# Two transformer layers on one core: an order of stages for each engine, the logarithm straight from PSUM, and the smallest distances spread by matmuls instead of a trip through DRAM

## The chip, the cores and the metric

The kernel runs on one core of a Trainium2 chip. The metric is the device time of one execution in microseconds (us); three executions of the kernel before gave 1302.82, 1306.47 and 1308.28 us.

## What is computed

The input is 16 items of 250 tokens with 256 features. The reference, cut to the steps that matter here:

```python
h = tok(x)                                   # causal filter of 32 taps, then two 256x256 projections: 251 tokens
h = h + attn0(layernorm(h))                  # "f": 16 heads of 16, causal, every 4th key masked, softmax
h = h + ffn0(layernorm(h))                   # 256 -> 1024 -> 256, hidden layer and weights rounded to 8-bit floats
h = h + attn1(layernorm(h))                  # "g": 16 heads, softmax over minus a distance:
    d2   = maximum(q2[:, None] + k2[None, :] - 2.0 * q @ k.T, 1e-12)
    attn = softmax(-sqrt(d2), axis=-1)
h = h + moe(layernorm(h))                    # 8 experts with shared weights, best expert by gate, 100 places each
```

A softmax is unchanged when the same number is taken from a whole row, so the kernel takes each query's smallest distance from its row before the exponential.

## The kernel before, in words

**Stages.** The work of an item is cut into some 90 named stages (`tok_s`, `f_t`, `g_b3`, ...). A letter f or g ahead of the name is the first or the second attention; `ff_` is the feed-forward layer. A stage is what all engines do for one result: TensorE (PE) computes it into PSUM, and VectorE (DVE) or ScalarE (ACT) read it.

- `tok_s`, `tok_h`: the filter and its projection. `f_y`, `f_t`, `f_z`, `f_t2` (and `g_`): normalisation on DVE and transposition on PE.
- `f_qk`, `f_w`, `f_o`, `f_u`, `f_n`: projections and transpositions of the attention. Queries and keys are split into a high and a low half-precision part, and the DMA queue of SyncE (SP) stacks the parts along the partitions in `Q` and `K`, so that one matmul of 128 rows gives a head's scores.
- `f_a0` to `f_a5`: scores with queries on the partitions, from which DVE takes each row's maximum (L1120, L1124). `f_m`: the maxima are transposed and sent as one more row into `Q`. `f_b0` to `f_b7`: scores again, two heads at a time and keys on the partitions, and ACT's exponential (L677). `f_v0` to `f_v3`: times the values (L769).
- The second attention: `g_a0` to `g_a7`, row minima on DVE (L1130); `g_m` and `g_near`: their root and transposition (L663, L665, L875, L669); `g_b`: squared distances with keys on the partitions (PE L900), clamped by DVE from PSUM into `gpr` (L1142), logarithm on ACT (L688); `g_d`: exponential of half the logarithm on ACT (L691), then GpSimd (POOL) subtracts the row's smallest distance (L592); `g_e`: exponential of its negative (L694); `g_v`: times the values.
- The row minima have to stand on all 128 partitions for that subtraction. SP writes them to a scratch tensor in DRAM (L500), waits for it, and reads it back with every partition reading the same rows (`nearb`, two DMAs of 512 KB, L506).

**Turns.** `PARTS` cuts the stages into three lags: in turn t the loop works on the first part of item t, the second of item t-1 and the third of item t-2. Turns 0 and 1 and the two after item 15 hold what then exists; turns 2 to 15 are a hardware loop. One list, `ORDER`, gives the sequence of the stages within a turn, and **every engine and SP's queue follow that one list**.

**PSUM.** Two pairs of banks (`pair`) hold scores, three single banks (`bank`) hold general results, one holds attention times values. Each pool hands its tiles out in turn. A result's count is kept per bank (`filled`), and `emptied` gives the readers that PE waits for before it writes a bank again. A `g_b` pair is free once DVE's clamp has read it.

Of the kernel before, what the change touches and what calls it, by code (L numbers as in the profile page):

```python
# [91 lines left out]
def stages(turn):  # L92

    return [s for s in ORDER if turn == "loop" or 0 <= turn - PART[s] < B]


def sequence(turn, stage, it):

    return Count(-PART[stage], 1, it) if turn == "loop" else Count(turn - PART[stage])

GENERAL = {"tok_s": 1, "tok_h": 1, "f_t": 1, "f_qk": 2, "f_w": 1, "f_m": 1, "f_n": 2, "f_u": 1, "f_o": 1,
           "f_t2": 1, "ff_a0": 1, "ff_a1": 1, "ff_a2": 1, "ff_a3": 1, "ff_b": 1,
           "g_t": 1, "g_qk": 2, "g_w": 1, "g_sq": 1, "g_near": 1, "g_n": 2, "g_u": 1, "g_o": 1, "g_t2": 1,
           "moe": 2, "count": 1}
SCORES = {**{f"f_a{n}": 1 for n in range(6)}, **{f"f_b{n}": 1 for n in range(8)},
          **{f"g_a{n}": 1 for n in range(8)}, **{f"g_b{n}": 1 for n in range(8)}}
# [33 lines left out]
class Banks:  # L142

    def __init__(self, tiles, full, uses):
        self.tiles, self.full, self.readers = tiles, full, {}
        self.place, self.users = {}, {}
        for turn in TURNS:
            users = self.users[turn] = [[] for _ in tiles]  # L150
# [1107 lines left out]
```

## Time and profile before

| | |
|---|---|
| median of 3 runs | 1306.47 us (1302.82 to 1308.28) |
| profiled execution | span 1301.2 us from first to last instruction; this span is the time of its own that the profile gives |
| PE, DVE, ACT, POOL busy | 80%, 63%, 57%, 28% of the span |
| mean granted TensorE clock | 0.94 of full speed |

A span of the profile starts with the first instruction and ends with the last; what lies around it is in the runs' times and not in the span. The profile is one execution; in it an engine's idle time is put down to what ended it. PE's busy time counts the pipelined end of a matmul that follows nothing, so it is a little more than the time between starts.

### The profile page before, as it was taken

Reading aid. Unit: us, or ns where it says so; the run is one execution under the profiler, and the core shown is the slowest. Engines: PE = TensorE matmul, PEld = TensorE weight load, DVE = VectorE, ACT = ScalarE, POOL = GpSimd, SP = SyncE. Lnnn points to the kernel's source line nnn. Section 1 sums busy time; section 2 is a strip of 40 time slices with the busy share of each in tenths; the row PEclk is TensorE's granted clock in tenths of the full one; section 3 lists DMA queues with packets and bytes.
Section 4 is the critical chain, followed back from the end, with each engine's and each line's share of the span. In section 5 each row is a group of like instructions: output and inputs, shape, how many; then the busy total and the mean of one; then the engine's idle time right before and its main releaser. Section 6 shows DMA issues by size and latency. Waiting matters only on the chain.

```text
span 1301.2 us, 23901 instructions
## 1 busy us (share of the span) xinstructions
PE 1044.6 (80%) x8284; PEld 775.9 (60%) x8284; DVE 819.6 (63%) x1679; ACT 740.2 (57%) x1265; POOL 364.7 (28%) x223
## 2 busy tenths in 40 slices
PE   3587797888979788887979798897979888896645
PEld 2366575666757566666757566665757566664422
DVE  2424757757676766767685775767585776766452
ACT  0042574847657474847657474856757484856461
POOL 5001231514223141513224051422323151423240
PEclk9788999999999999999999999999999999998965
DMA  4311122222222122322122212323112222320210
GB/s 142 84 29 28 47 36 43 43 41 57 30 64 28 50 24 41 57 41 57 25 64 30 53 24 41 57 37 62 25 49 32 39 51 41 57 32 35 30 37 8
DMA packets 51552, 57.60 MB, mean 44 GB/s; under 512 B 7698, under 2 KB 47180, under 8 KB 51532
## 3 DMA queue, kind: packets, MB, share of 16 engines
q1 hardware_dynamic: 51532, 57.34, 22.7%
q8 instruction: 12, 0.20, 0.1%
q14 instruction: 8, 0.07, 0.0%
HBM read 27.06 MB, written 4.24 MB: 24 GB/s over the span
## 4 chain that ended last, share of the span: by engine, by line
PE 54%; DVE 17%; DMA 9%; issue 8%; ACT 8%; SPq 3%; DVEq 0%; ACTq 0%
PE bank L741 12%; PE bank L945 8%; PE bank L769 7%; DMA xs<-in_x 5%; DVE gpr L1142 4%; DVE g_ext L1130 3%; DMA f_K<-f_kl 3%; PE bank L749 3%; PE bank L967 3%; PE pair L848 2%; PE bank L957 2%; PE bank L787 2%; PE pair L887 2%; ACT gpr L691 2%; ACT gpr L688 1%
## 5 line engine op out<-in xcount | busy, mean ns | idle before, releaser
L592 POOL TENSOR_TENSOR gpr<-gpr,nearb 128x1024 f32<-128x1024 f32 x128 | 270.2, 2133 | 454.9 <-DMA nearb<-near_scratch 319.1
L1142 DVE TENSOR_SCALAR gpr<-pair 128x1024 f32<-128x1024 f32 x128 | 151.4, 1216 | 67.4 <-PE pair L900 54.2
L1130 DVE TENSOR_REDUCE g_ext<-pair 128x4 f32<-128x1004 f32 x128 | 145.2, 1196 | 51.9 <-PE pair L862 51.7
L945 PE MATMUL bank<-f_yt,w 128*128 128x256 f32 x512 | 140.0, 423 | 5.2 <-ACT f_yt L707 5.2
L688 ACT ACTIVATE gpr<-gpr 128x1024 f32<-128x1024 f32 x128 | 134.3, 1051 | 13.8 <-DVE gpr L1142 12.9
L691 ACT ACTIVATE gpr<-gpr 128x1024 f32<-128x1024 f32 x128 | 132.8, 1051 | 0.5
L694 ACT ACTIVATE gpr<-gpr 128x1024 f32<-128x1024 f32 x128 | 131.1, 1053 | 0.0
L677 ACT ACTIVATE fpr<-pair 128x768 f32<-128x768 f32 x128 | 98.4, 812 | 35.8 <-PE pair L890 35.3
L945 PEld LDWEIGHTS bank<-f_yt,w 128*128 128x128 f32 x512 | 102.3, 210 | 23.9 <-DVE f_kl L1096 8.4
L862 PE MATMUL pair<-g_K,g_Q 128*128 128x256 f16 x512 | 80.9, 295 | 28.9 <-DVE g_ext L1130 27.7
L1124 DVE TENSOR_REDUCE f_ext<-pair 128x4 f32<-128x1024 f32 x64 | 75.4, 1219 | 27.0 <-PE pair L849 27.0
L769 PE MATMUL bank<-gpr,g_V 128*32 128x256 f32 (+1 forms) x1024 | 73.0, 405 | 16.4 <-ACT gpr L694 6.5
L900 PE MATMUL pair<-g_Q,g_K 128*128 128x256 f16 x512 | 76.7, 279 | 9.0 <-DVE gpr L1142 8.4
L862 PEld LDWEIGHTS pair<-g_K,g_Q 128*128 128x128 f16 x512 | 47.0, 105 | 57.8 <-DVE g_ext L1130 43.6
L1096 DVE SCALAR_TENSOR_TENSOR g_ql<-bank,col,g_qh 128x256 f16<-128x256 f32 x32 | 14.0, 480 | 97.3 <-ACT sq L651 97.3
L887 PE MATMUL pair<-f_Q,f_K 128*128 128x256 f16 x256 | 70.5, 275 | 2.8 <-DMA f_Q<-nm 2.4
L582 POOL TENSOR_TENSOR sq<-g_kh,g_kl 128x512 f32<-128x512 f16 x16 | 18.5, 1156 | 184.0 <-DVE g_kl L1096 184.0
L1120 DVE TENSOR_REDUCE f_ext<-pair 128x8 f32<-128x1024 f32 x32 | 39.2, 1224 | 44.1 <-PE pair L843 44.1
L630 ACT ACTIVATE st_<-bank 128x512 f32<-128x512 f32 x16 | 9.6, 597 | 100.5 <-PE bank L790 100.5
L714 ACT ACTIVATE h<-bank,col 128x256 fp8e4<-128x256 f32 x128 | 51.7, 473 | 25.6 <-PE bank L945 24.8
L900 PEld LDWEIGHTS pair<-g_Q,g_K 128*128 128x128 f16 x512 | 45.6, 99 | 33.2 <-DVE gpr L1142 18.1
L682 ACT ACTIVATE f_pv<-bank 128x256 f32<-128x256 f32 x64 | 24.6, 384 | 62.5 <-PE bank L769 62.5
(194 smaller groups left out, 2293.7 us busy)
## 6 DMA issues: line engine op xcount, KB each, us to landing
nearb<-near_scratch SPq DMA_DIRECT2D x32, 512.0 KB, 4.5
f_Q<-f_qh SPq DMA_DIRECT2D x32, 128.0 KB, 3.6
f_K<-f_kh SPq DMA_DIRECT2D x32, 128.0 KB, 4.4
g_Q<-g_qh SPq DMA_DIRECT2D x32, 128.0 KB, 3.6
g_K<-g_kh SPq DMA_DIRECT2D x32, 128.0 KB, 4.1
xs<-in_x SPq DMA_DIRECT2D x16, 128.0 KB
f_Q<-f_ql SPq DMA_DIRECT2D x16, 128.0 KB, 5.6
f_K<-f_kl SPq DMA_DIRECT2D x16, 128.0 KB, 5.8
```

What stands on the lines that cost most here:

```text
L592: po.tensor_tensor(t, t, nearb[:, h:h + 2, None, :].to_broadcast([P, 2, 2, TP]), ALU.subtract).then_inc(g_shift.sem, 1)
L677: ac.activation(fpr[:, h % NPF:h % NPF + 2, :], bank[:, :, 0:384], ACT.Exp, scale=HD ** -0.5).then_inc(sf.pr.sem, 1)
L688: ac.activation(slots, slots, ACT.Ln).then_inc(g_log.sem, 1)
L691: ac.activation(slots, slots, ACT.Exp, scale=0.5).then_inc(g_dist.sem, 1)
L694: ac.activation(slots, slots, ACT.Exp, scale=-1.0).then_inc(sg.pr.sem, 1)
L741: mm = pe.matmul(dst[:, n * TP:(n + 1) * TP], lhs[:, m, n * P:(n + 1) * P], rhs[:, m, :], start=(m == 0), stop=(m == 1))
L769: mm = pe.matmul(*args, start=(m == 0), stop=(m == 1), tile_position=(0, 32 * c), skip_group_check=True)
L862: mm = pe.matmul(bank[:, k, n * TP:(n + 1) * TP], g.Q[:, h, n * P:(n + 1) * P], g.K[:, h, :], start=True, stop=True)
L900: mm = pe.matmul(bank[:, k, n * TP:(n + 1) * TP], g.K[:, h, n * P:(n + 1) * P], g.Q[:, h, :], start=True, stop=True)
L945: mm = pe.matmul(bank[:, n * TP:(n + 1) * TP], w1[:, m, (2 * k + n) * P:(2 * k + n + 1) * P], f.yt2[:, m, :], start=(m == 0), stop=(m == 1))
L1130: ve.tensor_reduce(g.ext[:, :, h:h + 2].rearrange("p k h -> p h k"), bank[:].rearrange("p h (k t) -> p h k t", k=2)[:, :, :, 0:T], AX.X, A ...
L1142: ve.tensor_scalar(gpr[:, h % NPG:h % NPG + 2, :], bank[:], GUARD, None, ALU.max).then_inc(g_cl.sem, 1)
```

## The change

1. **An order per engine.** `PARTS` and `ORDER` give way to `PLAN`: for SP, POOL, ACT, PE and DVE a list of (stage, lag) of its own. The largest lag is 3 in place of 2, so there are three turns before the loop and three after it, and the loop runs 13 times. Results are counted per kind of result (`result`, 34 new semaphores; four go), no longer per bank.
2. **Logarithm from PSUM.** The clamp L1142 goes; ACT reads the pair itself. Layout: the two heads of a pair now stand beside each other for the same half of the keys.
3. **Smallest distances by matmul.** New stages `g_c0` to `g_c7` on PE: `head_row` holds, for each head, a 128x128 matrix whose row of that head is ones; times `near16` it writes the head's smallest distances into all partitions of a general bank. DVE then clamps and subtracts in one operation (`g_d`), reading `gpr` and that bank. `nearb`, the DRAM scratch, its three DMAs and POOL's subtraction go.
4. **First attention.** The row of maxima moves to row 96, and the first scores multiply rows 0 to 95 only, so the DMA that reset that row goes; the masked fourth key is now left out by DVE's access pattern (3 of 4 columns).

```diff
-ORDER = ["f_v3", "g_a4", "g_a5", "tok_s", "g_a6", "g_a7", "g_m", "tok_h", "g_near", "g_b0", "f_n", "g_d0",
...
+PLAN = {
+    "sync": [("f_ql", 1), ("f_kl", 1), ("f_m", 1), ("tok_x", 0), ("g_q", 2), ("g_k", 2), ("g_ql", 2),
...
+    "vector": [("g_a4", 3), ("f_y", 1), ("g_a5", 3), ("g_w", 3), ("f_o", 2), ("g_a6", 3), ("g_a7", 3), ("g_m", 3),
+               ("f_z", 2), ("f_q", 1), ("f_k", 1), ("g_d0", 3), ("g_d1", 3), ("g_d2", 3), ("g_d3", 3),
...
-            **{(f"g_a{n}", 0): (g_ext, n + 1) for n in range(8)}, **{(f"g_b{n}", 0): (g_cl, n + 1) for n in range(8)}}
+            **{f"g_a{n}": (g_ext, n + 1) for n in range(8)}, **{f"g_b{n}": (g_log, n + 1) for n in range(8)}}
...
+            step(po.affine_select(out=head_row[:], in_=head_row[:], compare_op=ALU.not_equal, fill=1.0, base=0,
+                                  pattern=[[-1, NH], [0, P]], channel_multiplier=1))
...
-                        ac.activation(slots, slots, ACT.Ln).then_inc(g_log.sem, 1)
+                        ac.activation(slots, sco.bank(stage)[:].rearrange("p k t -> p (k t)"), ACT.Ln).then_inc(g_log.sem, 1)
...
+                if stage.startswith("g_c"):
+                    pe.wait_ge(g_n16.sem, g_n16.at(b))
+                    bank_free(gen, turn, stage, it)
+                    for k in range(2):
+                        mm = pe.matmul(gen.bank(stage)[:, k * TP:(k + 1) * TP], head_row[:, 2 * int(stage[3:]) + k, :], near16[:, :],
+                                       start=True, stop=True)
+                    mm.then_inc(result(stage)[0].sem, 1)
...
-                    po.tensor_tensor(t, t, nearb[:, h:h + 2, None, :].to_broadcast([P, 2, 2, TP]),
-                                     ALU.subtract).then_inc(g_shift.sem, 1)
...
-                    ve.tensor_scalar(gpr[:, h % NPG:h % NPG + 2, :], bank[:], GUARD, None, ALU.max).then_inc(g_cl.sem, 1)
...
+                    ve.scalar_tensor_tensor(t, t, CLOSEST, shift[:, None, :].to_broadcast([P, 2, 2 * TP]),
+                                            ALU.max, ALU.subtract).then_inc(g_shift.sem, 1)
...
-                        ve.tensor_reduce(f.ext[:, 0, h:h + 8], bank[:].rearrange("p c (h k) -> p (c h) k", h=4),
-                                         AX.X, ALU.max).then_inc(f_ext.sem, 1)
+                        ve.tensor_reduce(f.ext[:, 0, h:h + 8], bank.rearrange("p (a s c) -> p a s c", a=8, c=4)[:, :, :, 0:3],
+                                         AX.XY, ALU.max).then_inc(f_ext.sem, 1)
```

Three places show how the order moves. **First, SP's queue at the start of a turn of the loop.** Before (the last stage of a turn writes `out`, and the first of the next one loads `xs`; then come the scratch trip and the first attention's stacking):

```order
L467 ISA
L467 DMA xs<-in_x 128x256
L468 ISA
L468 DMA xs<-in_x 122x256
L498 ISA
L500 DMA near_scratch<-near 16x256
L503 ISA
L506 DMA nearb<-near_scratch 128x2048 x2
L472 REGISTER_ALU
L474 DMA f_Q<-lead 1x16x256
L447 ISA
L450 DMA f_Q<-f_qh 16x8x512 x2
```

Now:

```order
L495 DMA f_Q<-f_ql 16x8x512
L497 REGISTER_ALU
L499 DMA f_K<-f_kl 16x8x512
L501 REGISTER_ALU
L503 DMA f_Q<-nm 1x16x256
L473 ISA
L473 DMA xs<-in_x 128x256
L474 ISA
L474 DMA xs<-in_x 122x256
```

`xs` now stands behind the row of maxima, ahead of the second attention's stacking, and no longer behind `out`; the scratch trip is gone.

**Second, PE around the filter `tok_s` (`toep`).** Before, near the start of a turn, between the matmuls for the second attention's minima (`pair<-g_K,g_Q`):

```order
L862 MATMUL pair<-g_K,g_Q 128x256 x4
L857 REGISTER_ALU
L862 MATMUL pair<-g_K,g_Q 128x256 x4
L782 ISA
L784 ISA
L787 MATMUL bank<-toep,xs 128x256
L790 MATMUL bank<-toep,xs 128x128
L787 MATMUL bank<-toep,xs 128x256
L790 MATMUL bank<-toep,xs 128x128
```

Now, near the end of a turn, between the experts (`weg`) and the second attention's first scores:

```order
L942 MATMUL bank<-weg,g_yt 128x264 x4
L776 ISA
L780 MATMUL bank<-toep,xs 128x256
L783 MATMUL bank<-toep,xs 128x128
L780 MATMUL bank<-toep,xs 128x256
L783 MATMUL bank<-toep,xs 128x128
L840 REGISTER_ALU
L771 REGISTER_ALU
L845 MATMUL pair<-g_K,g_Q 128x256 x4
```

The stage `tok_h` that reads the filter's result comes a turn's seam later, so ACT's eviction lies between them.

**Third, DVE behind the first attention's low parts (`f_kl`).** Before, the clamps of the second attention:

```order
L1096 SCALAR_TENSOR_TENSOR f_kl<-bank,col,f_kh 128x256 x2
L1142 TENSOR_SCALAR gpr<-pair 128x1024
L1139 REGISTER_ALU
L1141 REGISTER_ALU
L1142 TENSOR_SCALAR gpr<-pair 128x1024 x2
L1117 REGISTER_ALU
L1120 TENSOR_REDUCE f_ext<-pair 128x8
```

Now, the shifts with the spread distances (`bank`), six of them ahead of the first maxima:

```order
L1061 SCALAR_TENSOR_TENSOR f_kl<-bank,col,f_kh 128x256 x2
L402 REGISTER_ALU
L1117 SCALAR_TENSOR_TENSOR gpr<-gpr,bank 128x1024
L402 REGISTER_ALU
L1117 SCALAR_TENSOR_TENSOR gpr<-gpr,bank 128x1024
L402 REGISTER_ALU
L1117 SCALAR_TENSOR_TENSOR gpr<-gpr,bank 128x1024
L402 REGISTER_ALU
L1117 SCALAR_TENSOR_TENSOR gpr<-gpr,bank 128x1024 x3
L402 REGISTER_ALU
L1084 TENSOR_REDUCE f_ext<-pair 128x8
```

The eight clamps stood all along the first half of a turn; the eight shifts stand together, and PE's, ACT's and DVE's part in them are at three different places of three lists.

## Rows read from the trace of the kernel before

**Rows 1.** The page's first part: busy time and share of each engine.
```profile
PE 1044.6 (80%) x8284; PEld 775.9 (60%) x8284; DVE 819.6 (63%) x1679; ACT 740.2 (57%) x1265; POOL 364.7 (28%) x223
```

**Rows 2.** Timeline of ACT: the filter's eviction for items 2 and 15.
```profile
143.30 0.60 ACT L630 ACTIVATE st_<-bank 128x512 f32<-128x512 f32 x1 [2.33 <-PE bank L790]
1104.06 0.60 ACT L630 ACTIVATE st_<-bank 128x512 f32<-128x512 f32 x1 [4.74 <-PE bank L790]
```

**Rows 3.** Stretches by engine: 13 turns of the loop, the rest, the start.
```profile
core 0: us, PE busy (x) PEld busy (x) DVE busy (x) ACT busy (x) POOL busy (x), PEclk, DMA share, GB/s
143.90:1104.70 960.80, 822.30 (x6724) 617.34 (x6721) 659.64 (x1353) 599.08 (x1027) 281.00 (x156) 0.97 0.23 43
1104.70:1301.20 196.50, 132.92 (x925) 90.52 (x923) 108.45 (x230) 108.23 (x172) 58.77 (x31) 0.83 0.16 33
0.00:143.90 143.90, 89.34 (x639) 68.08 (x640) 51.48 (x98) 32.89 (x66) 24.95 (x36) 0.89 0.28 66
```

**Rows 4.** Stretches by engine: one turn, cut in three; columns as in rows 3.
```profile
577.30:609.00 31.70, 22.03 (x140) 15.75 (x136) 25.93 (x44) 15.23 (x28) 7.57 (x4) 0.95 0.19 60
609.00:632.00 23.00, 21.83 (x203) 16.58 (x204) 15.45 (x25) 18.89 (x29) 11.86 (x6) 1.00 0.23 21
632.00:651.50 19.50, 19.26 (x184) 15.11 (x183) 9.71 (x39) 12.16 (x25) 2.19 (x2) 1.00 0.31 42
```

**Rows 5.** Timeline of PE, first stretch of that turn: start, length, group, idle before.
```profile
577.33 1.05 PE L862 MATMUL pair<-g_K,g_Q 128*128 128x256 f16 x8
...
581.70 0.61 PE L862 MATMUL pair<-g_K,g_Q 128*128 128x256 f16 x4
...
585.38 0.82 PE L787 MATMUL bank<-toep,xs 128*128 128x256 f32 x2 [2.20 <-DMA xs<-in_x]
...
607.59 0.66 PE L749 MATMUL bank<-ident,f_y 128*128 128x128 f32 x4 [1.85 <-DVE f_y L1050]
```

**Rows 6.** Timeline of SP's queue at the same seam.
```profile
579.44 0.38 SPq L467 DMA_DIRECT2D xs<-in_x  x1
```

**Rows 7.** The page's costliest groups: line, out<-in, form, count, busy, mean ns, idle before.
```profile
L592 POOL TENSOR_TENSOR gpr<-gpr,nearb 128x1024 f32<-128x1024 f32 x128 | 270.2, 2133 | 454.9 <-DMA nearb<-near_scratch 319.1
L1142 DVE TENSOR_SCALAR gpr<-pair 128x1024 f32<-128x1024 f32 x128 | 151.4, 1216 | 67.4 <-PE pair L900 54.2
L1124 DVE TENSOR_REDUCE f_ext<-pair 128x4 f32<-128x1024 f32 x64 | 75.4, 1219 | 27.0 <-PE pair L849 27.0
```

**Rows 8.** Groups by line and form: DVE and ACT operations of other sizes.
```profile
L677 ACT ACTIVATE fpr<-pair 128x768 f32<-128x768 f32 x128 | 98.4, 812 | 35.8 <-PE pair L890 35.3
L1208 DVE SCALAR_TENSOR_TENSOR res<-z,s_g,g_hb 128x256 f32<-128x256 f32 x32 | 14.1, 481 | 2.1
L1173 DVE TENSOR_TENSOR z<-bank,row_be 128x256 f32<-128x256 f32 x32 | 13.6, 424 | 32.0 <-PE bank L967 32.0
L1157 DVE TENSOR_TENSOR f_hb<-bank,f_hb 128x512 f32<-128x512 f32 x16 | 11.1, 691 | 6.4 <-PE bank L741 6.4
```

**Rows 9.** Two lines of DVE alone: shortest, median, longest in ns.
```profile
L1043 DVE SCALAR_TENSOR_TENSOR f_inverse<-f_inverse x32: 148/160/2144, 35.5 to 1189.7; 128x2 f32<-128x2 f32 x32
L1045 DVE SCALAR_TENSOR_TENSOR f_inverse<-f_mean_var,f_inverse x32: 160/161/2052, 35.7 to 1191.2; 128x2 f32<-128x2 f32 x32
```

**Rows 10.** Timelines of DVE, POOL and ACT in the last turn.
```profile
1244.38 0.18 DVE L1135 TENSOR_SCALAR g_ext<-g_ext 128x32 f32<-128x32 f32 x1
1252.41 6.31 POOL L592 TENSOR_TENSOR gpr<-gpr,nearb 128x1024 f32<-128x1024 f32 x3 [15.89 <-DMA nearb<-near_scratch]
1270.45 1.99 ACT L694 ACTIVATE gpr<-gpr 128x1024 f32<-128x1024 f32 x2
```

**Rows 11.** Timelines of POOL and SP's queue at the start.
```profile
3.31 0.29 POOL L537 TENSOR_SCALAR_AFFINE_SELECT ident<-ident 128x128 f32<-128x128 f32 x1 [0.23 <-POOL ones L534]
6.21 3.52 POOL L562 MEMSET f_Q<- 128x4096 f16 x1
4.50 0.47 SPq L397 DMA_DIRECT2D sq<-in_tok_Wv  x1
```

More of the change, by code:

```diff
@@ L89 @@
-TURNS = [*range(LAST), "loop", *range(B, B + LAST)]
[L92 to L106, printed above, removed]
@@ new lines, with stages, sequence @@
+LAST = max(lag for plan in PLAN.values() for _, lag in plan)
+LAG = {eng: dict(plan) for eng, plan in PLAN.items()}
+TURNS = [*range(LAST), "loop", *range(B, B + LAST)]
+def stages(eng, turn):
+    return [s for s, lag in PLAN[eng] if turn == "loop" or 0 <= turn - lag < B]
+def sequence(eng, turn, stage, it):
+    return Count(-LAG[eng][stage], 1, it) if turn == "loop" else Count(turn - LAG[eng][stage])
+GENERAL = ["tok_s", "tok_h", "f_t", "f_q", "f_k", "f_w", "f_m", "f_n0", "f_n1", "f_u", "f_o", "f_t2", "ff_a0", "ff_a1",
+           "ff_a2", "ff_a3", "ff_b", "g_t", "g_q", "g_k", "g_w", "g_sq", "g_near", "g_n0", "g_n1", "g_u", "g_o", "g_t2",
+           "moe0", "moe1", "count", *(f"g_c{n}" for n in range(8))]
@@ L142 @@
 class Banks:
[L146 to L150, printed above, removed]
-            results = [(stage, k) for stage in stages(turn) for k in range(uses.get(stage, 0))]
-            for at, result in enumerate(results):
-                self.place[turn, result] = (at % len(tiles), len(users[at % len(tiles)]))
-                users[at % len(tiles)].append(result)
@@ new lines, in users, with bank, emptied @@
+    def users(self, turn, i):
+        return [s for s in stages("tensor", turn) if self.place.get(s) == i]
+    def bank(self, stage):
+        return self.tiles[self.place[stage]]
+    def emptied(self, turn, stage, it):
+        i = self.place[stage]
+        ahead = self.users(turn, i)
+        ahead = ahead[:ahead.index(stage)]
+        if ahead:
+            signal, count = self.readers[ahead[-1]]
+            return [(signal.sem, signal.at(sequence("tensor", turn, ahead[-1], it), count))]
+        for earlier in reversed(TURNS[:TURNS.index(turn)]):
+            if self.users(earlier, i):
+                break
+        else:
+            if turn != "loop":
+                return []
+            earlier = None
@@ L174, in emptied @@
         if turn != "loop":
-            was = sequence(B - 1 if earlier == "loop" else earlier, before[0], None)
-            return [(signal.sem, signal.at(was, count))]
-        own = self.users["loop"][i][-1]
+            was = self.users(earlier, i)[-1]
+            signal, count = self.readers[was]
+            return [(signal.sem, signal.at(sequence("tensor", B - 1 if earlier == "loop" else earlier, was, None), count))]
         waits = {}
-        for was in (own, before):
+        for was in [self.users("loop", i)[-1]] + ([self.users(earlier, i)[-1]] if earlier is not None else []):
@@ L627, in _, with evict @@
+            def evict(stage, b, dst, sig):
+                await_result(ac, stage, b)
+                ac.activation(dst[:].rearrange("p k t -> p (k t)"), gen.bank(stage)[:, :], ACT.Copy).then_inc(sig.sem, 1)
+            for turn, stage, b, it in turns(ac, "scalar"):
+                layer, sig = (f, sf) if stage[0] in "ft" else (g, sg)
                 if stage == "tok_s":
-                    bank, full, result = gen.filled(turn, stage, 0, it)
-                    ac.wait_ge(full, result)
-                    ac.activation(st_[:].rearrange("p k t -> p (k t)"), bank[:, :], ACT.Copy).then_inc(s_sT.sem, 1)
+                    await_read(ac, "tok_h", b)
+                    evict(stage, b, st_, s_sT)
@@ L1099, in _ @@
                 if stage in ("f_w", "g_w"):
[L1100 to L1101 removed]
+                    await_result(ve, stage, b)
                     ve.wait_ge(sig.pv.sem, sig.pv.before(b))
```

704 lines of the change are left out of this document (316 added, 388 removed), and 25 rows, old and new, of tables (ORDER, PARTS, PLAN).

## The prediction

> **What bounds the kernel now.** Read the page's busy times first: no engine is full; TensorE (PE) comes nearest with 80% [rows 1]. So cut the run in time. ACT evicts the filter's result once per item; from item 2 to item 15 that is 1104.06 - 143.30 = 960.8 us for 13 turns, **73.9 us a turn** [rows 2]. In those turns PE is busy 822.3 / 13 = 63.3 us a turn, DVE 50.7, ACT 46.1, POOL 21.6 [rows 3]: PE sets the turn, and 10.6 us of each is PE waiting.
>
> Now cut one turn in three [rows 4]. From the second attention's minima to the feed-forward's start (A), 31.7 us pass with PE busy for 22.0; DVE has the most work there, 25.9. From there to the first attention's maxima (B), 23.0 us hold 21.8 of PE; in the rest (C), 19.5 hold 19.3. **Nearly all of the waiting, 9.7 us, is in A.** The timeline of PE shows how: after the minima's matmuls it stands until 585.38 for `xs`, and at 607.59 for DVE's normalisation [rows 5]. `xs` is late because SP's queue sends it as the first thing of a turn, 579.44, 5.9 us before PE's start on it, behind the end of the turn before [rows 6].
>
> **The change part by part.** The sum is made against the profiled execution's span, 1301.2 us, which lies 5.3 below the runs' median of 1306.5.
>
> *Off PE's path.* POOL's subtraction, 128 of 2133 ns, and its 319 us of waiting for `nearb` [rows 7] go. POOL's 21.6 us a turn are hidden by PE's 63.3, so their price in the loop is what they do to others: two tiny operations of DVE, 0.16 us as a rule, take up to 2.14 us [rows 9] in the turns where POOL is subtracting; in the one I followed, that was the wait for `f_y` at 607.59. The two lines cost DVE about 1.7 us a turn.
> The Trainium skill, SBUF — State Buffer, in its section on the engine ports, says why: an operation of VectorE with two inputs in SBUF and a GpSimd operation that reads SBUF exclude each other for a whole instruction. By that rule the additions that POOL keeps could still hold DVE now and then; by the rows alone all of it goes. The sum would differ by 0 to 1.7 us a turn on DVE, which has slack.
>
> *DVE.* Eight clamps of 1216 ns leave [rows 7]. Eight clamp-and-shift operations come. No row shows one of 1024 elements with three operands; the 256-element one takes 481 ns, and two-tensor operations of 512 and 256 elements take 691 and 424, so 1.04 ns an element [rows 8]: 481 + 768 x 1.04 = 1.28 us. Bounds: 1.22, as the clamp, and 4 x 481 = 1.92. I take 1.28, the slope being the nearest: +0.5 us a turn (0 to +5.6). Six maxima over 3 of 4 columns take 1219 - 256 x 1.04 = 0.95 us if only the columns read count, 1.22 if not: -1.6 us (0 to -1.6). With the 1.7 above, DVE stands at 50.7 + 0.5 - 1.6 - 1.7 = 47.9 us a turn.
>
> *ACT.* The logarithm reads 1024 elements from PSUM. Reading 768 takes 812 ns [rows 8], so 0.81 to 1.08 us, as long as now. What is new is that a pair of banks comes free when ACT has read it, no longer DVE. ACT has 28 us of slack a turn.
>
> *PE.* Sixteen matmuls of 256 columns more. Eight take 1.05 us and four 0.61, so one costs 0.11 [rows 5]: +1.8 us a turn. **PE's floor becomes 63.3 + 1.8 = 65.0 us.**
>
> *The order.* SP sends `xs` right behind the row of maxima, some 18 us of PE's work before `tok_s`, which moves to the turn's end: its wait (2.2 us in the profile's column, some more ahead of it) goes, and so does the eviction's wait, since `tok_h` follows a seam later. In A the clamps leave DVE: 25.9 - 5 x 1.22 - 1.7 = 18.1, plus the counting and one value eviction moved in (about 2.7), 20.8 us against PE's 22.0 - 2.3 (the filter) + 3.1 (`g_w`, `f_v2`, `g_b5`) = 22.8. So A changes its limit from DVE to PE, and its minima for DVE alternate with distances for ACT, which empties the pairs from two sides. In B, DVE rises to 15.5 - 3.6 + 10.2 - 1.6 = 20.5 us against 21.8 + 1.8 - 0.4 = 23.2 of PE and 18.9 of ACT: close, but PE's. C stays PE's, 19.3 + 2.3 - 2.7 = 18.9. The sum of the three is 64.9, again the floor.
> How much waiting is left above it? B and C leave 1.4 us now with all their dependences; A's kind of chain is spread over other work. I take **1.5 us: 66.5 us a turn**. Bounds: 63.0, since busy time counts pipelined ends that vanish when PE doesn't stop; 71.5, if A keeps half of its 9.7 and each shift costs PE 0.2.
>
> *The queues.* SP loses three DMAs of the scratch trip and one row reset a turn. What it newly has behind a wait: the first attention's stacking stands behind `out`, at the seam, as `xs` did; it has the next turn's head to land in. No one waits there if DVE's count is on time.
>
> *Start and end.* 30 more semaphores are set before the first load, which starts at 4.50 us after 63 of them [rows 11]: +2.1. POOL makes `head_row` first: 16 x 0.25 by the selection's length, and half of a 3.52 us memset [rows 11], 6 us, which delays the later weights; of that I put 3 on the path (0 to 6). Of the last turns: in the very last, DVE has the minima at 1244.38, the first subtraction starts at 1252.41, and ACT's last exponential ends at 1272.4 [rows 10]. Without the trip the first shift comes some 3 us behind the minima (root, transposition, eviction, spreading), and ACT has done 10 to 11 of its 24 passes of about 1 us before: -13 (-5 to -16). The turn before it and the second turn lose DVE's stalls and POOL's lag: -5 and -3.
>
> *Sum.* Thirteen turns between evictions and the almost full turn 16: 14 x (66.5 - 73.9) = -103.6. With -13 - 5 - 3 + 2.1 + 3 it is -119.5: a span of 1181.7, and with 5.3 around it **1187 us**. 0.5% (6.5 us) is about what a measurement of this kernel can tell from no change.
>
> **The rivals.**
> *PE at its floor.* If the lists leave PE no wait, 63.0 a turn: 14 x 3.5 = 49 less, 1138. For it: C runs like that now. Against: DVE within 3 us of PE in A and B. Chance 0.14.
> *The spread results hold PE.* Each `g_c` takes a general bank that only DVE's shift frees, and three banks serve everything; PE, in order, stands behind it, and the clock falls where PE stops: 0.95 in A with its waits, 1.00 in B and C [rows 4]. At 71 us a turn: 14 x 4.5 = 63 more, 1250; at 0.95 in B and C as well, 0.05 x 42 = 2 us a turn alone, 1216. Chance 0.16.
> The Trainium skill, TensorE: Matmul & The Clock Gate, in its section on psum-queue depth-cycling, describes that loss: micro-stops between groups while PSUM is cycled make the clock swing. By that rule the time is in this rival's 1216 to 1250; the rows show the clock low only where the stops are microseconds long.
> *Serial shifts, slower than before.* A shift needs PE's spread and ACT's root, and ACT stands in order behind exponentials that need earlier shifts. If the lists let each pair pass through DVE alone, PE waits 1.28 + 0.5 us for each of eight: 14 us above the floor, 79 a turn, 14 x 5 = 71 more than now less 16 at the ends: 1362. It decides from about 74.5 us a turn on, that is 1.2 us of PE's waiting for each shift. Against: six shifts stand in a row on DVE, and the spread for two is written ahead. Chance 0.05.
> *The waiting only moves.* DVE and PE trade places and the turn stays at 73 to 74: within 0.5% apart from the ends, about 1300. Chance 0.05.
>
> **How the numbers follow.** The forecast, 64.5 to 69.5 a turn, has the remaining 0.60. The range reaches from 1130 (62.4 a turn, below the floor's rival) to 1255 (71.4, the upper bound), and leaves out 0.05 below, half of it the unknown ends, and 0.13 above. Faster: 0.60 + 0.14 + 0.16 and a little of the last rival, 0.92; no change 0.03; slower 0.05.
>
> **What would show it.** Right: evictions of the filter 65 to 68 us apart; PE busy over 95% of a turn; no wait of PE for `xs`; no DVE operation of two elements over 0.3 us in the loop's first half; the shift at 1.2 to 1.4 us; A at 22 to 25 us. Wrong: PE's idle time before `g_c` or the groups behind it at over 3 us a turn; ACT's logarithm waiting, with PE waiting for the pair behind it; a shift near 1.9 us; DVE busier than PE.

## The result, and the profile after

The changed kernel takes **1134.18 us** (median of 4 runs, 1130.98 to 1137.54) against 1304.64 beside it (1301.74 to 1308.28): a ratio of **0.868, interval 0.865 to 0.872**, 170 us less. The forecast was 1187, its range 1130 to 1255. The sign and the mechanism (PE's waiting goes, and the turn comes down to PE's own work) were right; the time is that of the first rival, PE at its floor (1138), and lies 4 us above the range's lower end. The profiled execution took 1132.29 us, its span 1130.5.

The page's first part of the changed kernel, then the filter's evictions of items 2 and 15 from ACT's timeline, against [rows 1, 2]:

```profile
PE 1022.4 (90%) x8540; PEld 782.5 (69%) x8540; DVE 764.1 (68%) x1679; ACT 728.6 (64%) x1265; POOL 98.8 (9%) x98
```
```profile
134.44 0.59 ACT L613 ACTIVATE st_<-bank 128x512 f32<-128x512 f32 x1
950.28 0.59 ACT L613 ACTIVATE st_<-bank 128x512 f32<-128x512 f32 x1
```

Thirteen turns take 815.8 us: **62.76 us a turn**, where they took 73.9. The evictions no longer wait for PE: the filter's result is there before ACT comes to it. From item 3 on all evictions are 62.7 us apart; before, the distances went from 72.7 to 74.9.

The stretches by engine, as in [rows 3], and then one turn cut in three, at the feed-forward's start (593.5) and within the first attention's maxima (612.4), so at other places than in [rows 4] (columns as there):

```profile
134.40:950.30 815.90, 803.84 (x6931) 623.41 (x6930) 610.65 (x1350) 588.57 (x1029) 60.57 (x51) 1.00 0.17 34
950.30:1130.50 180.20, 138.40 (x1003) 97.60 (x1001) 110.72 (x240) 107.11 (x174) 9.49 (x8) 0.88 0.11 20
0.00:134.40 134.40, 80.19 (x610) 61.47 (x611) 42.72 (x90) 32.91 (x65) 28.70 (x39) 0.92 0.30 71
...
575.00:593.50 18.50, 17.77 (x113) 14.18 (x114) 17.32 (x40) 12.57 (x23) 1.29 (x1) 1.00 0.13 35
593.50:612.40 18.90, 18.90 (x175) 14.50 (x174) 15.09 (x19) 17.87 (x28) 1.27 (x1) 1.00 0.13 21
612.40:637.70 25.30, 25.16 (x250) 19.29 (x248) 14.60 (x49) 14.81 (x31) 2.19 (x2) 1.00 0.24 43
```

PE is busy 803.84 of 815.90 us, 98.5%, at a granted clock of 1.00 (0.97 before). The 9.7 us of waiting of stretch A in [rows 4] are down to 0.7 in the first piece, and the two others leave 0.14. DVE (47.0 us a turn) and ACT (45.3) lie beside PE, POOL has 4.7.

PE's timeline at the seam and the spread, and SP's queue, against [rows 5, 6]:

```profile
569.72 0.60 PE L780 MATMUL bank<-toep,xs 128*128 128x256 f32 x2
592.61 0.61 PE L875 MATMUL bank<-near,head_row 128*128 128x256 f16 x4 [0.19 <-DVE f_kl L1061]
```
```profile
555.02 0.35 SPq L473 DMA_DIRECT2D xs<-in_x  x1
```

`xs` is sent 14.7 us before PE reads it, and PE does not stop for it. The spread waits 0.19 us.

Groups of DVE and ACT, against [rows 7, 8]:

```profile
L1117 DVE SCALAR_TENSOR_TENSOR gpr<-gpr,bank 128x1024 f32<-128x1024 f32 x128 | 151.3, 1215 | 55.8 <-PE bank L875 52.2
L687 ACT ACTIVATE gpr<-pair 128x1024 f32<-128x1024 f32 x128 | 129.3, 1025 | 40.9 <-PE pair L886 40.5
L1088 DVE TENSOR_REDUCE f_ext<-pair 128x4 f32<-128x768 f32 x64 | 59.5, 949 | 3.3 <-PE pair L834 3.2
```

The shift takes 1.215 us (1.28 was taken, bounds 1.22 and 1.92), the logarithm from PSUM 1.025, a maximum over three columns 0.949. DVE's idle time before the shift is DVE waiting for PE, which is the direction of a kernel that PE bounds. The two-element operations of [rows 9], here L1017 and L1019 (no lines shown), take at most 0.163 us.

### The profile page after: what moved, and what is told of

Read it like the earlier page. It is cut to its first block, busy times and chain, and to the rows that moved or that the text cites. A ratio compares the mean times of both kernels' runs of the same rounds, so it can differ in the third digit from the quotient of the medians.

```text
span 1130.5 us, 24608 instructions
## 1 busy us (share of the span) xinstructions
PE 1022.4 (90%) x8540; PEld 782.5 (69%) x8540; DVE 764.1 (68%) x1679; ACT 728.6 (64%) x1265; POOL 98.8 (9%) x98
## 4 chain that ended last, share of the span: by engine, by line
PE 61%; DVE 22%; issue 9%; ACT 3%; DMA 2%; SPq 1%; DVEq 1%; ACTq 0%
PE bank L736 12%; PE bank L924 9%; PE bank L764 9%; DVE g_ext L1105 8%; PE bank L942 3%; PE bank L875 3%; PE pair L866 3%; PE pair L833 3%; PE bank L934 2%; PE bank L745 2%; PE bank L901 2%; PE pair L827 2%; DVE f_stats L1004 1%; PE pair L886 1%; PE pair L828 1%
## 5 line engine op out<-in xcount | busy, mean ns | idle before, releaser
L1117 DVE SCALAR_TENSOR_TENSOR gpr<-gpr,bank 128x1024 f32<-128x1024 f32 x128 | 151.3, 1215 | 55.8 <-PE bank L875 52.2
L687 ACT ACTIVATE gpr<-pair 128x1024 f32<-128x1024 f32 x128 | 129.3, 1025 | 40.9 <-PE pair L886 40.5
L693 ACT ACTIVATE gpr<-gpr 128x1024 f32<-128x1024 f32 x128 | 133.9, 1062 | 6.8 <-DVE gpr L1117 6.7
L690 ACT ACTIVATE gpr<-gpr 128x1024 f32<-128x1024 f32 x128 | 135.7, 1061 | 0.0
L924 PE MATMUL bank<-f_yt,w 128*128 128x256 f32 x512 | 123.4, 385 | 0.8 <-ACT f_yt L613 0.8
L924 PEld LDWEIGHTS bank<-f_yt,w 128*128 128x128 f32 x512 | 92.4, 190 | 13.7 <-ACT f_yt L613 1.0
L577 POOL TENSOR_TENSOR f_hb<-f_h,row_fo 128x512 f32<-128x512 f32 x16 | 20.4, 1275 | 553.1 <-DVE g_h L1141 542.0
L709 ACT ACTIVATE h<-bank,col 128x256 fp8e4<-128x256 f32 x128 | 54.1, 480 | 15.4 <-PE bank L924 15.4
L1088 DVE TENSOR_REDUCE f_ext<-pair 128x4 f32<-128x768 f32 x64 | 59.5, 949 | 3.3 <-PE pair L834 3.2
L868 PE MATMUL pair<-f_Q,f_K 128*128 128x128 f16 x256 | 56.7, 221 | 0.0
L867 PE MATMUL pair<-mask_k,identb 128*128 128x128 bf16 x256 | 56.7, 221 | 0.0
L869 PE MATMUL pair<-mask_k,identb 128*128 128x128 bf16 x256 | 56.6, 221 | 0.0
L764 PE MATMUL bank<-fpr,f_V 128*32 128x256 f32 (+1 forms) x1024 | 54.9, 332 | 0.6 <-ACT f_pv L676 0.6
```

What stands on the lines that cost most here:

```text
L687: ac.activation(slots, sco.bank(stage)[:].rearrange("p k t -> p (k t)"), ACT.Ln).then_inc(g_log.sem, 1)
L690: ac.activation(slots, slots, ACT.Exp, scale=0.5).then_inc(g_dist.sem, 1)
L693: ac.activation(slots, slots, ACT.Exp, scale=-1.0).then_inc(sg.pr.sem, 1)
L764: mm = pe.matmul(*args, start=(m == 0), stop=(m == 1), tile_position=(0, 32 * c), skip_group_check=True)
L924: mm = pe.matmul(gen.bank(stage)[:, n * TP:(n + 1) * TP], w1[:, m, (2 * k + n) * P:(2 * k + n + 1) * P], f.yt2[:, m, :], start=(m == 0), s ...
L1117: ve.scalar_tensor_tensor(t, t, CLOSEST, shift[:, None, :].to_broadcast([P, 2, 2 * TP]), ALU.max, ALU.subtract).then_inc(g_shift.sem, 1)
```

## The experiments

Two theories were to be told apart first: that a turn is **PE's own work**, its instructions one behind the other, or that **a chain through DVE and ACT** sets it and PE keeps pace. Then: which part of the change brought the gain, the order or the computing; and what POOL's work costs beside it. All runs were timed in three rounds beside the kernel before; "a turn" is again the mean of 13 turns between the filter's evictions.

### More and less work for PE: spread_twice, no_mask_in_maxima

```diff
-                    for k in range(2):
+                    for k in (0, 1, 0, 1):
                         mm = pe.matmul(gen.bank(stage)[:, k * TP:(k + 1) * TP], head_row[...], near16[:, :], start=True, stop=True)
```


> The changed kernel, in which each g_c issues its two spreading matmuls twice (the second pair overwrites the first with the same values). Theory 'PE's own work': a turn of 62.7 us is nothing but PE's instructions one behind the other, so 16 matmuls more at 0.11 us cost their full 1.76 us a turn, 14 to 16 times: 25 to 28 us, a time of 1158 to 1163 (ratio 0.886 to 0.891), and the turn at 64.4 to 64.6 us. Rival 'a chain through DVE and ACT': PE only keeps pace and has room, 0 to 5 us, 1134 to 1139. Rival 'PE stands behind the spread' (banks freed late by the shift): more than the matmuls themselves, over 30 us.

Measured: 1155.17 us, ratio 0.888 (0.882 to 0.894), 64.23 us a turn: 1.47 of the 1.76 us are paid, a little less than the first theory's range. The stretch of 13 turns (columns as in [rows 3]):

```profile
137.00:971.90 834.90, 823.12 (x7138) 644.50 (x7137) 612.00 (x1350) 592.99 (x1028) 60.51 (x51) 1.00 0.17 33
```

PE's busy time is 63.3 us a turn in place of 61.8, its waiting stays at 0.9. So the whole rise is PE's own work, 0.09 us for each of the 16 matmuls and not 0.11; where the other 0.3 us went was not found. No stop behind the spread appears.

```diff
-                            pe.matmul(o, f.Q[0:LEAD, h, 0:P], f.K[0:LEAD, h, 0:P], start=True, stop=False)
-                            mm = pe.matmul(o, identb[:, :], mask_q[:, :], start=False, stop=True)
+                            mm = pe.matmul(o, f.Q[0:LEAD, h, 0:P], f.K[0:LEAD, h, 0:P], start=True, stop=True)
```
(and the same for the four groups of 256 columns)

> The changed kernel, in which the first attention's maxima (f_a0 to f_a5) are taken without the 32 mask matmuls, so over later positions too: the row's shift before the exponential can only be larger than the row's own maximum, and the masks of the f_b groups stay. Theory 'PE's own work': 32 matmuls of 128 columns at 0.055 us leave, 1.76 us a turn, 25 to 28 us in all: 1106 to 1110 (ratio 0.847 to 0.850), turn 60.9 to 61.1. Rival 'a chain through DVE and ACT': nothing PE saves is seen, 1130 to 1137. In between, 1112 to 1128, if DVE (0.95 us for each of six maxima) now holds PE in that one place.

Measured: 1120.16 us, ratio 0.8615 (0.856 to 0.867), 61.92 us a turn: 0.83 us less, where 1.76 us of matmuls left. That is the range in between. So more work for PE is paid, and of less work only part comes back: the next limit stands less than 1 us below PE's floor.

### More work for DVE: all_columns

```diff
-bank.rearrange("p (a s c) -> p a s c", a=8, c=4)[:, :, :, 0:3]
+bank.rearrange("p (a s c) -> p a s c", a=8, c=4)[:, :, :, 0:4]
```
(and the same with `a=4` for the four groups of 256 columns)

> The changed kernel with the six maxima over all four columns in four again, 1024 elements in place of 768: DVE 1.6 us a turn more, if a maximum takes 1.22 in place of 0.95 us. Theory 'PE's own work': DVE has 15 us of slack a turn, 0 to 6 us, 1134 to 1140 (ratio 0.868 to 0.873). Theory 'DVE holds PE at the first attention's maxima' (without the mask matmuls 1.76 us less of PE gave back only 0.8): between a third and all of the 1.6 us a turn is paid, 8 to 25 us, 1142 to 1160. If the columns read did not count for a maximum's time, nothing: 1134.

Measured: 1147.87 us, ratio 0.884 (0.879 to 0.889), 63.58 us a turn. The group of the maxima and PE's wait for their last result in this kernel, from its page and its list of waits (us in total, times, longest):

```profile
L1088 DVE TENSOR_REDUCE f_ext<-pair 128x4 f32<-128x1024 f32 x64 | 76.6, 1216 | 2.7 <-PE pair L834 2.7
```
```profile
PE bank L856 <- DVE f_ext L1088: 8.5, 16, 1.3
```

DVE gets 1.6 us a turn more and has 15 us free, yet 0.82 us is paid. The largest part is at one place, where the transposition of the maxima (`f_m`) needs the last of six: this wait is 8.5 us over the run, about 0.5 a turn, and with three columns 1.3 us over the run. The rest lies in smaller waits and in PE's busy time. The same wait stands below PE's floor when the mask matmuls leave (4.2 us of it there, beside others). So the three columns, from the fourth part of the change, are worth 12 to 14 us here (by the turns and by the medians); the prediction had counted them as DVE's and hidden.

### A late load: xs_late

`tok_x` is the load of `xs`.

```diff
-    "sync": [("f_ql", 1), ("f_kl", 1), ("f_m", 1), ("tok_x", 0), ("g_q", 2), ..., ("g_sq", 2), ("out", 3), ...
+    "sync": [("f_ql", 1), ("f_kl", 1), ("f_m", 1), ("g_q", 2), ..., ("g_sq", 2), ("tok_x", 0), ("out", 3), ...
```


> The changed kernel with one entry of SP's list moved: the load of xs is issued behind the four row DMAs of g_sq instead of behind the row of maxima, 569.4 instead of 555.0 us in the profiled turn, where PE starts on it at 569.7. Theory 'PE's own work': PE is never waited out of its turn, so each microsecond that it stands for xs (about 3 to 4 us, an issue and a landing) is paid in every turn: 16 x 3 to 4 = 45 to 65 us, 1180 to 1200 (ratio 0.903 to 0.918), with PE's wait for xs visible before L780. Rival 'a chain through DVE and ACT': the filter is not on that chain, 0 to 10 us, 1134 to 1144.

Measured: 1240.54 us, ratio 0.952 (0.946 to 0.959), 70.41 us a turn, 7.65 more than the changed kernel; more than either range. The load's issue and PE's timeline at the filter, then the stretches around it:

```profile
626.28 0.36 SPq L474 DMA_DIRECT2D xs<-in_x  x1
631.74 1.22 PE L781 MATMUL bank<-toep,xs 128*128 128x256 f32 x2 [5.21 <-DMA xs<-in_x]
```
```profile
626.50:632.00 5.50, 0.29 (x2) 0.26 (x2) 1.45 (x8) 0.00 (x0) 0.00 (x0) 0.81 0.17 48
632.00:635.00 3.00, 3.00 (x11) 2.45 (x12) 0.00 (x0) 0.00 (x0) 0.00 (x0) 0.50 0.00 0
635.00:638.00 3.00, 3.00 (x40) 1.56 (x42) 1.66 (x5) 1.00 (x3) 0.00 (x0) 0.71 0.00 0
638.00:642.00 4.00, 3.82 (x38) 3.11 (x31) 3.79 (x10) 3.14 (x5) 1.27 (x1) 1.00 0.16 49
```

From the load's issue to PE's start it takes 5.5 us, of which PE stands 5.2, where 3 to 4 of waiting had been expected. And the wait is not the whole price: behind it PE is granted 0.50, its lower level of 1.2 GHz, for 3 us, and 0.71 over the next 3. That is 3 x 0.50 + 3 x 0.29 = 2.4 us of work done late, and 5.2 + 2.4 = 7.6 is the turn's loss. Here every microsecond that PE stands is paid, and this stop of 5 us half as much again.

### The square of order and computing: one_list, pool_dram

`one_list` keeps the new computing and writes every engine's list from the single order of before. DVE's list shows what that means for the shifts (`g_d`):

```diff
-    "vector": [..., ("f_q", 1), ("f_k", 1), ("g_d0", 3), ("g_d1", 3), ("g_d2", 3), ("g_d3", 3), ("g_d4", 3), ("g_d5", 3), ...
+    "vector": [..., ("g_d0", 2), ("f_y", 0), ("g_d1", 2), ("g_d2", 2), ("f_o", 1), ("f_z", 1), ("f_q", 0), ("f_k", 0), ("g_d3", 2), ...
```


> The computing of the changed kernel (spreading on PE, shift on DVE, logarithm from PSUM, maxima over three of four columns, no DRAM scratch) under the order of the kernel before: one list for all engines, g_c n on PE at the place of g_d n, the load of xs at tok_s. Theory 'the order': the gain came from the lists per engine, so most of it goes: PE waits again in the stretch from the minima to the feed-forward, turn 68 to 74 us, time 1215 to 1310 (ratio 0.93 to 1.00). Rival 'the computing': the gain came from taking POOL, the clamp and the scratch trip out of the way, turn 62.7 to 65.5 us, time 1134 to 1180 (ratio 0.868 to 0.904). Between 1180 and 1215 each has a real share.

Measured: 1354.76 us, ratio **1.041 (1.035 to 1.048): slower than the kernel before**, beyond both ranges; 77.7 us a turn. Its waits, PE's and then DVE's:

```profile
PE bank L746 <- DVE f_y L1025: 45.9, 32, 4.9
PE bank L925 <- DVE gpr L1118: 31.4, 15, 2.1
PE bank L781 <- DMA xs<-in_x: 29.1, 13, 2.5
PE pair L846 <- DVE g_ext L1106: 27.8, 50, 2.0
```
```profile
DVE gpr L1118 <- ACT gpr L691: 147.2, 76, 6.2
```

The shift stands in DVE's order behind a root that ACT has not made yet, 9 us of waiting a turn, and PE's feed-forward group stands behind the shift, since the spread sits in a general bank that only the shift frees: 2 us a turn. The other large waits of PE, for `f_y`, `xs` and the minima, are as in the kernel before (46.3, 28.2 and 27.7 us there). The stretch of 13 turns:

```profile
141.20:1151.10 1009.90, 857.97 (x6932) 647.18 (x6930) 622.07 (x1353) 594.46 (x1027) 61.40 (x52) 0.96 0.18 27
```

So PE is busy 66.0 us a turn and waits 11.7, against 63.3 and 10.6 before: the spread's own work, a slightly lower clock and 1 us more of waiting make it slower. The time is close to that of the prediction's rival of serial shifts (79 us a turn, 1362), but its mechanism is not what is seen: that rival has PE standing 14 us a turn behind the shifts, and here it is 2; the rest is the waiting of the old order.

`pool_dram` is the other corner: the new lists, without `g_c`, with the trip and POOL's subtraction of before. It is not all of the old computing: the logarithm from PSUM and the first attention's part stay new, and DVE's lower bound is an operation of its own, ahead of POOL's.

```diff
+    "sync": [("f_ql", 1), ("f_kl", 1), ("g_near", 3), ("f_m", 1), ...
+    "gpsimd": [("g_d0", 2), ..., ("g_d7", 2), ("f_r", 0), ("g_p", 1), ("g_r", 1)],
...
-                    ve.scalar_tensor_tensor(t, t, CLOSEST, shift[...], ALU.max, ALU.subtract).then_inc(g_shift.sem, 1)
+                    ve.tensor_scalar(t, t, CLOSEST, None, ALU.max).then_inc(g_cl.sem, 1)
```


> The lists per engine of the changed kernel with the old way of spreading: no g_c on PE; SP sends the roots through DRAM to nearb right behind f_kl, POOL subtracts (eight of 2.13 us), DVE keeps only the lower bound, on SBUF, at the places of the shifts. Together with the single list under the new computing (1355 us) it completes the square of order and computing. PE's own work falls by 1.8 us a turn. The trip and POOL's 17 us make the first shift some 6 us later than now and the last some 5 to 6, and ACT stands at the first exponential with the feed-forward's evictions behind it. Theory 'each microsecond PE stands is paid': 62.7 - 1.8 + 5 to 6 + 1 to 2 of lower clock = 67 to 69 us a turn, 1195 to 1225 (ratio 0.915 to 0.94): the order alone is worth most of the gain. Theory 'order and computing need each other': 72 us a turn and more, 1265 to 1360, about the kernel before or slower. If the trip were hidden, 1106 to 1134.

Measured: 1321.47 us, ratio 1.018 (1.014 to 1.023), 75.1 us a turn. SP's queue, POOL's first subtractions and PE's wait in one turn, from the timelines:

```profile
605.92 0.34 SPq L515 DMA_DIRECT2D near_scratch<-near  x1
609.37 0.82 SPq L521 DMA_DIRECT2D nearb<-near_scratch  x2
```
```profile
613.35 13.01 POOL L613 TENSOR_TENSOR gpr<-gpr,nearb 128x1024 f32<-128x1024 f32 x6 [26.38 <-DMA nearb<-near_scratch]
```
```profile
618.74 1.94 PE L790 MATMUL bank<-gpr,g_V 128*32 128x256 f32 x16 [10.83 <-issue]
```

One stop of 10.8 us a turn, in front of the second attention's first values, and the granted clock falls to 0.93 over the 13 turns. ACT's roots are evicted at 602.7; the trip takes until 613.3, of which 3.2 us are the place behind `f_kl` where this experiment put it. So, in ratios to the kernel before:

| | DRAM trip and POOL | spread and shift by PE and DVE |
|---|---|---|
| single list | 1 | 1.041 |
| lists per engine | 1.018 | **0.868** |

As tried here, each half alone loses, by 4.1% and 1.8%. The gain of 170 us is neither the order's alone nor the computing's alone; these lists are an order for this computing. An order made for the trip might do better than `pool_dram`'s, and a single list made for the spread better than `one_list`'s; neither was tried, beyond the one entry that the next run moves.

### The early load alone: one_list_xs_early

Against `one_list`:

```diff
-    "sync": [("tok_x", 0), ("f_q", 0), ..., ("f_m", 0), ("g_q", 1), ...
+    "sync": [("f_q", 1), ..., ("f_m", 1), ("tok_x", 0), ("g_q", 2), ...
```
(all other lags one higher)

> As one_list (1355 us, the new computing under the single list), with the load of xs alone sent early, behind the row of maxima of the item before. In one_list PE waits 29 us for xs, 2.1 us a turn. Theory 'many waits in a row, each paid': that and some clock, 2 to 4 us a turn, 1295 to 1325 (ratio 0.99 to 1.02), the waits for f_y and the shift staying. Rival 'the early load of xs is the gain of the order': 1134 to 1230. Rival 'the wait moves to the next one (the filter's second matmul, f_y)': 1340 to 1355.

Measured: 1294.62 us, ratio 0.998 (0.996 to 1.000), 73.3 us a turn: 4.35 us a turn less than `one_list`, for a wait that the list of waits puts at 2.1. The rest is mainly PE's busy time, down from 66.0 to 64.0 us a turn for the same matmuls, with the granted clock of the 13 turns up from 0.96 to 0.99. PE's waits for `f_y` (45.5 us), the shift (31.5) and the minima (28.6) stayed as they were. The remaining 10.6 us to the changed kernel's 62.76 lie in the other lists; which of their entries carry how much was not separated.

### POOL beside DVE: pool_busy, pool_apart, pool_onto

```diff
+                if stage.startswith("g_d"):
+                    po.wait_ge(g_dist.sem, g_dist.at(b, n2 + 1))
...
+                    po.tensor_tensor(idle[:], idle[:], idle16[:, None, :].to_broadcast([P, 4, TP]), ALU.subtract).then_inc(g_idle.sem, 1)
```


> The changed kernel with POOL given work that nobody needs: eight subtractions of 128x1024 elements a turn on tiles of its own, each released by ACT's root, of the size of the subtractions that the change took from POOL (2.13 us). Theory 'what POOL does costs nothing while PE is full': 0 to 4 us, 1134 to 1138 (ratio 0.868 to 0.871), with DVE's two-element operations at up to 2.1 us again and DVE's time for L1017 and L1019 up by about 1.7 us a turn. Theory 'POOL's stalls of DVE were part of the bound': DVE's normalisation f_y stands again in front of PE's transposition and everything behind it, 1.7 us a turn and more, 24 to 40 us, 1158 to 1175.

Measured: 1216.12 us, ratio 0.937 (0.933 to 0.942), 68.2 us a turn: **82 us for work that nobody waits for**, above both ranges. Its trace named the places: DVE's normalisations of `f_y` and `f_z`, and the addition of `g_h`. So the eight subtractions of a turn were split, four and four, by what DVE does beside them.

> As pool_busy (1216 us), with four of its eight idle subtractions a turn: those released by the roots g_d0, g_d4, g_d5 and g_d6, which in the changed kernel's trace (roots ending at 576.6, 595.0, 599.4 and 603.8 us) would run where DVE has only operations that read a bank. Theory 'POOL holds only DVE's operations with two tiles of SBUF as operands': 0 to 8 us over the changed kernel, 1134 to 1142 (ratio 0.868 to 0.874). Rival 'POOL's work slows the rest evenly': half of the 82 us, 1165 to 1185.

> As pool_apart, with the other four: those released by g_d1, g_d2, g_d3 and g_d7, which would run where DVE normalises (the two-element operations of f_y at 582.4 to 583.0 and of f_z at 589.6 to 590.2) and adds g_h (608.3). Theory 'POOL holds only DVE's operations with two tiles of SBUF as operands': nearly all of pool_busy's 82 us, 1195 to 1216 (ratio 0.92 to 0.937). Rival 'POOL's work slows the rest evenly': the same as pool_apart, 1165 to 1185.

Measured: `pool_apart` 1133.59 us, ratio 0.873 (0.870 to 0.876), 62.73 us a turn; `pool_onto` 1216.21, ratio 0.937 (0.933 to 0.940), 68.21 a turn. The stretch of 13 turns of `pool_apart`, then two lines of its DVE (shortest, median, longest in ns):

```profile
137.70:953.20 815.50, 803.63 (x6931) 623.13 (x6930) 610.84 (x1350) 587.89 (x1029) 171.56 (x103) 1.00 0.17 34
```
```profile
L1030 DVE SCALAR_TENSOR_TENSOR f_inverse<-f_inverse x32: 160/161/163, 39.2 to 1031.9; 128x2 f32<-128x2 f32 x32
L1150 DVE TENSOR_TENSOR g_h<-ffo,f_hb x16: 691/692/693, 113.0 to 1048.7; 128x512 f32<-128x512 f16 x16
```

The same of `pool_onto`:

```profile
137.60:1024.30 886.70, 818.99 (x6931) 624.05 (x6929) 680.08 (x1350) 590.21 (x1029) 171.26 (x103) 0.99 0.16 31
```
```profile
L1030 DVE SCALAR_TENSOR_TENSOR f_inverse<-f_inverse x32: 160/162/2033, 38.5 to 1108.8; 128x2 f32<-128x2 f32 x32
L1150 DVE TENSOR_TENSOR g_h<-ffo,f_hb x16: 692/1886/1962, 111.4 to 1125.5; 128x512 f32<-128x512 f16 x16
```

POOL's column is the same in both, 171.6 and 171.3 us. In the first, DVE's column stands at 610.8, that of the changed kernel, and nothing is paid. In the second, DVE's operations with two operands in SBUF last almost as long as POOL's subtraction of 2.13 us, DVE's column grows by 69.2 us, 5.3 a turn, and the turn by 5.5: all of it is on the path. The shift, which takes one operand from PSUM, keeps its 1.22 us in both. Two operands are not the whole rule: a scaling of `g_ext` (128x32, one operand in SBUF) took 1.51 us in place of 0.18 where it met a POOL subtraction behind the loop of `pool_onto`. The Trainium skill, SBUF — State Buffer, in its section on who interferes with whom, gives the rule (a DVE instruction with two SBUF inputs contends with a GpSimd instruction that reads SBUF). These two runs agree, 82 us against none.

### A faster version: early_start, early_start2

Both also leave out the mask matmuls, as `no_mask_in_maxima` does; the diffs show the other edits.

```diff
-            for s in signals:
-                sp.sem_inc(s.sem, s.per * s.by)
             load(wvt, halves(wts["tok_Wv"]), loaded_filter)
...
+            for s in signals:
+                sp.sem_inc(s.sem, s.per * s.by)
...
-            for t in (f.Q, f.K, g.Q, g.K):
+            po.wait_ge(pre_dve, 1)
+            for t in (f.Q, f.K, g.Q, g.K, near16, head_row):
```


> The changed kernel without the mask matmuls in the maxima (as in no_mask_in_maxima, 1120 us) and with another start: SP issues the filter's loads before it sets the semaphores, POOL makes near16, head_row and the big zeroed tiles only after DVE's two bias tiles. In the changed kernel the first load starts at 6.74 us, the bias tiles take 4.53 us beside POOL's zeroing, and PE starts at 24.2. Expected: first load 6 us earlier, the bias tiles 0.5 to 1 us in place of 4.5: PE starts at 13 to 16 us, and if the later loads keep up, 7 to 11 us off the whole, 1109 to 1113 (ratio 0.851 to 0.856). If the weights' later loads or the rows behind POOL's zeroing become late instead, 0 to 4 us off, 1116 to 1120.

Measured: 1125.97 us, ratio 0.869 (0.865 to 0.873): a miss. PE did start at 13.3 us, but POOL's zeroing now lay beside `f_y`, and SP's rows and weights behind it. DVE's and PE's timelines, of `early_start` and then of `early_start2`:

```profile
26.59 4.88 DVE L1023 TENSOR_SCALAR f_y<-f_h,f_mean_var,f_inverse 128x256 f32<-128x256 f32 x2
...
58.88 1.01 PE L829 MATMUL pair<-f_K,f_Q 96*128 96x128 f16 x8 [19.79 <-DMA f_K<-f_kl]
```
```profile
27.44 0.73 DVE L1024 TENSOR_SCALAR f_y<-f_h,f_mean_var,f_inverse 128x256 f32<-128x256 f32 x2
...
43.63 1.01 PE L830 MATMUL pair<-f_K,f_Q 96*128 96x128 f16 x8 [8.74 <-DMA f_K<-f_kl]
```

```diff
-            po.wait_ge(pre_dve, 1)
             for t in (f.Q, f.K, g.Q, g.K, near16, head_row):
+                if t is g.Q:
+                    po.wait_ge(pre_dve, 1)
...
                 load(col1[:], wts["c_b1"], loaded_rest)
+                sp.wait_ge(made, MADE)
+                for dst, at, src in ((f.K, LEAD, 0), ...
```


> As early_start (1126 us), in which PE started at 13.3 in place of 24.2 us but the first scores came at 58.9, since the rows and the other weights stood in SP's queue behind POOL's zeroing (31.3 us). Now POOL zeroes f_Q and f_K ahead of DVE's bias tiles and the rest behind them, and SP sends the weights ahead of the rows. Expected: POOL done at 24 to 26 us, f_y's scaling no longer held, the first scores at 44 to 50 us: 10 to 14 us less than early_start, 1108 to 1116 (ratio 0.850 to 0.857), below no_mask_in_maxima's 1120. If the loads' landing now decides, the first scores at 52 to 58 and 1118 to 1126.

Measured: **1109.58 us, ratio 0.8555 (0.852 to 0.859)**, with the first scores at 43.6 us in place of 54.1. Its median is 24.6 us below that of the changed kernel, which was timed on another occasion; by the ratios to the kernel before (0.8555 and 0.868) it is about 17 us. Somewhat over half of it is the masks' and the rest the start's: the profiled spans are 1130.5 us, 1118.0 without the masks and 1107.7.

## Why the prediction came out as it did

**The floor, the term that was too large.** The prediction added 1.8 us of spread to 63.3 us of PE busy time and put 1.5 us of waiting on top: 66.5 us a turn. Measured: 61.8 us busy (803.84 / 13) and 0.9 of waiting, 62.76: below the forecast's 64.5 to 69.5 and even below its lower bound of 63.0. The range held because it reached down to 62.4. Of the difference, 0.57 us is the waiting and 3.17 the floor itself. The same matmuls are longer in the trace of before than in that of after; two groups of each, before and then after:

```profile
L945 PE MATMUL bank<-f_yt,w 128*128 128x256 f32 x512 | 140.0, 423 | 5.2 <-ACT f_yt L707 5.2
L787 PE MATMUL bank<-toep,xs 128*128 128x256 f32 x64 | 26.5, 506 | 29.3 <-DMA xs<-in_x 28.2 <-DVEq L1018 1.2
```
```profile
L924 PE MATMUL bank<-f_yt,w 128*128 128x256 f32 x512 | 123.4, 385 | 0.8 <-ACT f_yt L613 0.8
L780 PE MATMUL bank<-toep,xs 128*128 128x256 f32 x64 | 19.4, 384 | 1.2 <-DVEq L992 1.2
```

The filter's matmul, the one behind the wait for `xs`, fell from 506 to 384 ns. **Busy time in a stretch with waits holds part of their price**: the pipelined ends that stand beside the profile before, and matmuls at the lower clock. `one_list` shows it without any change of the matmuls: it runs the same ones as the changed kernel, 6932 and 6931 in 13 turns, and is busy 66.0 us a turn with them in place of 61.8. About 2.2 of the 3.17 us are the clock: [rows 3] grant 0.97 over 73.9 us a turn, 0.03 x 73.9, and now it is 1.00. The other 1.0 us, an estimate by difference, fits the pipelined ends, which no run separates. The prediction gave these ends as a reason for its lower bound of 63.0, did not take the clock's 0.97 out, and then took the sum of busy times all the same. Of the error of 51 us against the span (1181.7 forecast, 1130.5 measured), the 13 turns carry 13 x (66.5 - 62.76) = 49.

**Where the waiting went.** Right: in the 13 turns PE waits for neither `xs` nor `f_y`, no two-element operation exceeds 0.163 us, and PE is busy 98.5% of a turn. Stretch A as [rows 4] cut it is gone: its shifts lie at the feed-forward's start and behind it now. Wrong was the sign of evictions 65 to 68 us apart: they are 62.7.

**DVE, ACT.** Right within 0.07 us an operation; DVE stands at 47.0 us a turn (47.9 forecast). Wrong was "hidden" for DVE's small terms. `all_columns` shows half of 1.6 us paid at one place, `pool_onto` all of 5.3.

**POOL.** The prediction priced POOL's stalls of DVE at 1.7 us a turn, as DVE's, with slack beside them. Under the new lists the same kind of stall costs 5.5 us a turn of the kernel's time when it falls on `f_y`, `f_z` and `g_h`. In the trace of before it looked cheap, and under the single list taking it away bought nothing that can be seen: `one_list` has no such stall (the longest two-element operation there takes 0.163 us), and PE waits 45.9 us for `f_y`, against 46.3 before. The additions that POOL keeps hold none of the two-element operations, 0.163 us at most.

**The rivals.** *PE at its floor* came (given 0.14). *The spread results hold PE*: doubling the spread cost less than its matmuls, so no. The Trainium skill, TensorE: Matmul & The Clock Gate, in its section on psum-queue depth-cycling, would have the clock swing; the 13 turns stand at 1.00. *Serial shifts*: not here, and not in `one_list` either, whose 77.7 us a turn come near it with only 2 of its 14 us behind the shifts. *The waiting only moves*: not here; `one_list_xs_early` ends at its time, 73.3 a turn, with a stop behind the shift in place of one for `xs`.

**Start and end.** The first load moved from 4.50 to 6.74 us, 2.24 later (2.1 forecast), and `head_row` cost POOL 3.8 us (6). Then two errors cancelled: the second turn lost 9.7 us (65.7 to 56.0) where 3 were forecast, and from the last eviction on the kernel lost 16.9 (197.1 to 180.2) where the forecast had 25.4 (7.4 for turn 16, 13 and 5 for the last two).

## What to carry to other kernels

Take PE's floor from a stretch without waits at full clock, not from busy time with waits in it: the same matmuls were 61.8 us in one order and 66.0 in another. Before calling a small stall free because another engine waits there too, ask what it costs once that wait is gone: the same POOL work cost nothing or 82 us by its place alone. A new way of computing and the order around it have to be judged together; here, in the forms tried, each alone was slower.
